# Node and gate stages of a graph-attention kernel as one program by blocks; the experts' POOL and VectorE programs written out

## The chip, the cores and the metric

The kernel runs on one core of one Trainium2 chip. The core has five engines that each take their own stream of instructions in order: TensorE (PE; matrix products and transposes), VectorE (DVE), ScalarE (ACT), GpSimd (POOL; here mostly DMAs whose addresses come from a list of indices, so gathers and scatters) and SyncE (SP; plain DMAs). They wait for each other by semaphores. The metric is the time of one execution on the device in microseconds (us).

## What is computed

One layer of a graph network on 6250 nodes of 256 features and 200,000 edges, and then a layer of eight experts of which each node uses two. Cut to what matters, with `ln` a layer norm without parameters:

```python
h = ln(x)                                             # 6250 x 256
q, k, v = split(h @ W_qkv.T + b_qkv)                  # 8 heads of 32
att = softmax over the edges into a node of (q[dst] * k[src]).sum(-1) / sqrt(32)
agg = segment_sum(att * v[src], dst)                  # 6250 x 256
x = x + agg @ W_ff.T + b_ff

xn = ln(ln(x)) * gamma + beta                         # the second ln has its own eps
logits = xn @ Wr + br                                 # 8 experts
top_vals, top_idx = top_k(logits, 2)
w = softmax(top_vals)
for e in range(8):
    y_e = gelu(xn @ W1[e] + b1[e]) @ W2[e] + b2[e]    # 256 -> 512 -> 256
    x = x + y_e * (weight of e for this node, 0 where it was not chosen)
```

## The kernel before

Nodes are held in 49 blocks of 128 rows. The program has stages, each an `nc.Block`, with a barrier between two of them: projections (q, k, v of all nodes, written to tables in DRAM), edges (`phase_attention`), nodes (`phase_node`, L1018), gate (`phase_gate`, L1279) and experts (`phase_experts`, L1510). Inside a stage each engine has its own program, in the order in which it is written; nothing reorders it.

**Edges.** POOL gathers key/value rows by index (L731); the sums come out in SBUF as `core.acc`, for each block 8 sums of exponentials and the 256 sums of the values. SP loads two small rows per batch; VectorE's scans wait for them.

**Nodes.** SP loads the parameters. Then seven rounds of seven blocks. VectorE makes reciprocals of the sums, POOL multiplies the values by them into `n_o` (L1110) and adds `b_ff` to the rows of x (L1116), TensorE transposes `n_o`, ScalarE copies that to SBUF (`n_oT`), TensorE multiplies by W_ff, VectorE adds product and x into the place of the old sums (L1139) and normalizes each row twice: moments (L1150, L1154), reciprocal (L1156), scaling (L1163). The result goes to `z_table` in DRAM. TensorE transposes it, ScalarE applies gamma and beta while it copies (L1212), and TensorE multiplies by `Wr` to the logits. x of a round is loaded by one DMA of SP when the buffer of the round before is free. After the first round's `z` SP also issues the weights of all eight experts, 8 MB.

**Gate.** On the logits of all 49 blocks at once VectorE finds the two largest by some fifty small instructions, each of which waits for the one before. TensorE counts, with a product by a triangle of ones, which place each (node, expert) gets in a list sorted by expert; each expert's list is rounded up to pairs of 128 places (56 pairs in all). Then seven rounds: TensorE multiplies the gate by `b2`, VectorE adds that to the output rows, SP writes these to `out`, and POOL copies 14 columns of indices (L1348, L1350) and scatters 14 times 128 records (node, weight) into `place_table` in DRAM (L1355). These scatters can start only when the places are known, and those only when all counts are.

**Experts.** `place_table` is read back as `places`. For each pair of 128 places POOL copies two columns of indices (L1548), gathers two times 128 rows of `z_table` (L1552), copies the two columns of the pair three earlier (L1560), and scatters that pair's two times 128 rows with addition into `out` (L1565). The second copy and a scatter wait until the scatters before have landed (`added`). TensorE transposes the rows (L1617), VectorE applies gamma and beta, TensorE forms the hidden layer (L1631), ScalarE the Gelu, TensorE the output (L1639), VectorE multiplies by the weight. POOL's and VectorE's programs are loops of two pairs per step, TensorE's and ScalarE's are a loop per expert.

## Time and profile before

| | |
|---|---|
| median of 3 runs | 3211.4 us (3209.68 to 3213.65) |
| the profiled execution | 3207.23 us |
| its span, first to last instruction | 3205.4 us |
| PE busy | 2726.8 us, 85% of the span |
| VectorE busy | 2301.4 us, 72% |
| POOL busy | 2083.8 us, 65% |
| ScalarE busy | 1966.1 us, 61% |

The profile is one execution on the chip. Busy time is that of the instructions themselves; waits, register work and the issue of plain DMAs count as idle. An average over the span mixes stages with different limits, so the stages have to be read apart. PEclk is the clock that TensorE was granted, as a share of 2.4 GHz: 0.50 is its lower level of 1.2 GHz. A row of waits gives the engine and line that waited, whom it waited for, how long in all and how many times. "issue" is time in which an engine waited for nothing that the profile shows.

### The profile page before, as it was taken

Reading aid. Unit: us, or ns where it says so; the run is one execution under the profiler, and the core shown is the slowest. Engines: PE = TensorE matmul, PEld = TensorE weight load, DVE = VectorE, ACT = ScalarE, POOL = GpSimd, SP = SyncE. Lnnn points to the kernel's source line nnn. Section 1 sums busy time; section 2 is a strip of 40 time slices with the busy share of each in tenths; the row PEclk is TensorE's granted clock in tenths of the full one; section 3 lists DMA queues with packets and bytes.
Section 4 is the critical chain, followed back from the end, with each engine's and each line's share of the span. In section 5 each row is a group of like instructions: output and inputs, shape, how many; then the busy total and the mean of one; then the engine's idle time right before and its main releaser. Section 6 shows DMA issues by size and latency. Waiting matters only on the chain. (4 is left out here: it accounts for less than half of the span.)

```text
span 3205.4 us, 55687 instructions
## 1 busy us (share of the span) xinstructions
PE 2726.8 (85%) x12452; PEld 2071.5 (65%) x12452; DVE 2301.4 (72%) x5106; ACT 1966.1 (61%) x6060; POOL 2083.8 (65%) x2242
## 2 busy tenths in 40 slices
PE   8979999989999999989899999988757670799998
PEld 5557667667766776667677776766435530677776
DVE  7769999999999999999999999998535530222222
ACT  1168888888888888888888888887322210222222
POOL 1067777777777777777777777777123156576776
PEclk9989999999999999999999999999666655899999
DMA  5667777777777777777777777777342120233332
GB/s 174 143 199 214 213 214 214 212 213 214 214 214 214 214 214 215 213 214 214 213 213 215 214 214 214 214 213 197 65 153 69 52 70 12 53 60 60 59 60 35
DMA packets 239726, 528.37 MB, mean 165 GB/s; under 512 B 61994, under 2 KB 120484, under 8 KB 239333
## 3 DMA queue, kind: packets, MB, share of 16 engines
q0 software_dynamic: 158528, 464.24, 52.4%
q1 hardware_dynamic: 74261, 54.14, 5.9%
q10 hardware_dynamic: 6672, 6.95, 0.7%
q8 instruction: 107, 1.75, 0.2%
q14 instruction: 158, 1.29, 0.1%
HBM read 485.01 MB, written 43.82 MB: 165 GB/s over the span
## 5 line engine op out<-in xcount | busy, mean ns | idle before, releaser
L731 POOL DMA_INDIRECT a_kv_ring<-kv_table,a_meta x1664 | 1585.9, 953 | 616.1 <-issue 450.7
L879 PE MATMUL a_total<-a_kv_ring,a_onehot 128*128 128x264 f32 x3328 | 945.1, 408 | 153.0 <-DVE a_total L826 138.6
L863 PE MATMUL a_q_edge<-acc,a_onehotT 128*128 x3328 | 893.4, 391 | 35.5 <-DVE a_prod L747 20.2
L879 PEld LDWEIGHTS a_total<-a_kv_ring,a_onehot 128*128 128x128 f32 x3328 | 576.8, 193 | 278.1 <-DVE a_kv_ring L814 160.4
L863 PEld LDWEIGHTS a_q_edge<-acc,a_onehotT 128*128 128x128 f32 x3328 | 586.8, 191 | 235.2 <-issue 172.0
L747 DVE TENSOR_TENSOR a_prod<-a_q_edge,a_kv_ring 128x512 f32<-128x512 f32 x832 | 567.9, 683 | 171.7 <-DVE a_att L756 90.5
L950 ACT ACTIVATE a_onehot<-iota_bf,a_meta 128x128 f32<-128x128 bf16 x1664 | 576.0, 402 | 9.9 <-DMA a_meta<-meta_table 9.9
L814 DVE TENSOR_TENSOR a_kv_ring<-a_p,a_kv_ring 128x512 f32<-128x512 f32 x832 | 563.3, 678 | 18.0 <-ACT a_p L991 17.4
L756 DVE TENSOR_REDUCE a_att<-a_prod 128x16 f32<-128x512 f32 x832 | 558.1, 671 | 0.4
L969 ACT COPY acc<-a_total 128x264 f32 x832 | 314.7, 378 | 384.2 <-PE a_total L879 345.7
L960 ACT ACTIVATE a_onehot<-a_onehot,ones 128x256 f32<-128x256 f32 x832 | 434.0, 522 | 0.1
L971 ACT ACTIVATE a_total<-a_total,keep 128x264 f32<-128x264 f32 x831 | 385.7, 464 | 0.0
L934 ACT COPY a_onehotT<-a_tp 128x256 f32<-128x256 f32 x832 | 308.3, 371 | 31.1 <-PE a_tp L850 28.2
L850 PE MATMUL a_tp<-ident,a_onehot 128*128 128x128 f32 x1664 | 320.0, 274 | 2.1 <-ACT a_onehot L960 2.1
L850 PEld LDWEIGHTS a_tp<-ident,a_onehot 128*128 128x128 f32 x1664 | 235.8, 142 | 88.5 <-ACT a_onehot L960 3.2
L1654 ACT ACTIVATE e_hT<-e_hp,b 128x256 f32<-128x256 f32 x224 | 104.6, 473 | 305.7 <-PE e_hp L1631 305.5
L1589 DVE TENSOR_SCALAR e_xnT<-e_tp,gamma,beta 128x256 f32<-128x256 f32 x112 | 55.7, 539 | 304.7 <-PE e_hp L1631 218.9
L1565 POOL DMA_INDIRECT out<-e_y,e_node_out x112 | 178.7, 1596 | 68.4 <-DVE e_y L1601 38.2
L1631 PE MATMUL e_hp<-e_xnT,w 128*128 128x256 f32 x896 | 204.4, 382 | 0.0
L1639 PE MATMUL e_yp<-w,e_hT 128*128 128x256 f32 x896 | 202.5, 379 | 0.0
L1639 PEld LDWEIGHTS e_yp<-w,e_hT 128*128 128x128 f32 x896 | 170.2, 190 | 23.1
L1631 PEld LDWEIGHTS e_hp<-e_xnT,w 128*128 128x128 f32 x896 | 167.2, 192 | 20.7
(245 smaller groups left out, 2393.7 us busy)
## 6 DMA issues: line engine op xcount, KB each, us to landing
a_kv_ring<-kv_table,a_meta POOLq DMA_INDIRECT x1664, 3.7
kv_table<-p_kv SPq DMA_DIRECT2D x49, 256.0 KB, 2.3
w<-in_W SPq DMA_DIRECT2D x2, 4096.0 KB
a_begins<-begins_table SPq DMA_DIRECT2D x104, 64.5 KB, 3.8
n_x<-in_x SPq DMA_DIRECT2D x7, 896.0 KB, 5.1
z_table<-n_ln SPq DMA_DIRECT2D x49, 128.0 KB, 1.7
out<-acc SPq DMA_DIRECT2D x7, 896.0 KB, 4.1
p_x_t<-in_x ACTq DMA_DIRECT2D x6, 896.0 KB, 5.7
```

Source lines behind the costliest of these rows:

```text
L731: pool.indirect_dma_start(kv_ring[:, 2 * slot + u, :], None, d["kv_table"], bass.IndirectOffsetOnAxis(ap=meta[:, c, 2 * n + u:2 * n + u + ...
L747: dve.tensor_tensor(prod[:, n % 2, :].rearrange("p (u k) -> p u k", u=2), q_edge[slot % 3][:, :].rearrange("p (u k) -> p u k", u=2), kv_ri ...
L756: dve.tensor_reduce(att[:, c, n * 2 * HEADS:(n + 1) * 2 * HEADS], prod[:, n % 2, :].rearrange("p (g k) -> p g k", k=DH), X, ALU.add).then_ ...
L814: dve.tensor_tensor(v, p.unsqueeze(3).to_broadcast([P, 2, HEADS, DH]), v, ALU.mult).then_inc(pv_done, 1)
L850: mm = pe.transpose(tp[s % 2][:, u * P:(u + 1) * P], onehot[:, (c * STEPS + s) % RING_STEPS, u, :], core.ident[:, :])
L863: mm = pe.matmul(q_edge[(c * STEPS + s) % 3][:, u * D:(u + 1) * D], onehotT[:, s % 2, u, :], core.acc[:, bass.ds(blk * W + (W + HEADS), D) ...
L879: mm = pe.matmul(total[:, 0:W], onehot[:, slot, u, :], kv_ring[:, 2 * slot + u, D - HEADS:2 * D], start=False, stop=True, skip_group_check ...
L950: ins = act.activation(onehot[:, slot, u, :], core.iota_bf[:, :], ACT.Abs, scale=-1.0, bias=receiver[:, u:u + 1])
L960: act.activation(onehot[:, slot, :, :], onehot[:, slot, :, :], ACT.Relu, scale=-1.0, bias=core.ones[:, 0:1]).then_inc(onehot_done, 1)
L971: act.activation(total[:, 0:W], total[:, 0:W], ACT.Copy, scale=core.keep[:, bass.ds(at(STEPS, n - LAG), 1)]).then_inc(kept, 1)
L1631: mm = pe.matmul(hp[c][:, 0:PAIR], core.w1[:, e, k, c * P:(c + 1) * P], xnT[:, k, :], start=(k == 0), stop=(k == KC - 1))
L1639: mm = pe.matmul(yp[half][:, 0:D], hT[:, c, half * P:(half + 1) * P], core.w2[:, e, c, :], start=(c == 0), stop=(c == HC - 1))
```

## The change

**Nodes and gate become one stage**, written out over the 49 blocks, one step each, with the gate done on groups of blocks (`SIZES`) inside the same stream of instructions. o is formed by VectorE; `b_ff` comes in by a third product of one row; the two layer norms become one set of moments with a corrected epsilon; ScalarE forms `z` with one instruction per block; gamma goes into `wr`, beta into the router's bias. SP loads x block by block into eight slots, and writes each block's output rows and `z` by DMAs of their own.

```diff
+SIZES = (3, 4, 7, 7, 7, 7, 7, 4, 3)
...
+REGION = 2 * -(-ROWS // PAIR)
+COLUMNS = (EXPERTS - 1) * REGION + 2 * (PAIRS - EXPERTS + 1)
```

**Fixed regions.** `place_table` gets a region of 50 columns of 128 places for each expert, so a node's place is known as soon as its own group's counts and those of the groups before are. POOL scatters the records of a group as soon as that group's places are there. At the end VectorE works out which columns of the regions make up the 112 places that the experts use, POOL gathers these with one DMA, and the weights are formed from the difference of the two logits that each record holds.

```diff
+                for t in range(GROUPS_OF):
+                    pool.wait_ge(placed, t + 1)
+                    for n in range(FIRST_OF[t], LAST_OF[t] + 1):
+                        for r in range(TOP):
+                            pool.indirect_dma_start(d["place_table"],
+                                                    bass.IndirectOffsetOnAxis(ap=place_i[:, n, r:r + 1], axis=0),
+                                                    record[:, n, r, :], None).then_inc(scattered, 16)
+                pool.wait_ge(source_done, 1)
+                pool.wait_ge(scattered, 16 * TOP * BLOCKS)
+                pool.indirect_dma_start(taken[:, :, :].rearrange("j p k -> j (p k)"), None,
+                                        d["place_table"].rearrange("(j p) k -> j (p k)", p=P),
+                                        bass.IndirectOffsetOnAxis(ap=source_i[0:PLACES, 0:1], axis=0)
...
+                for n in range(XSLOTS):
+                    load_x(n)
+                for n in range(END):
+                    if n < BLOCKS:
+                        write_out(n)
+                    if n + XSLOTS < BLOCKS:
+                        load_x(n + XSLOTS)
+                    for q in pairs_at(n, 2):
+                        for m in ROW_PAIRS[q][2]:
+                            write_z(m)
+                    if n == 24:
+                        sp.dma_start(core.b2[:, :, :], d["b2"].partition_broadcast(P)).then_inc(core.b2_in, 16)
+                    if n in (28, 34):
+                        load_expert(sp, core, d, 0 if n == 28 else 1)
...
+                for n in range(END):
+                    if n < BLOCKS:
+                        node_rows(n)
+                    if n + 2 < BLOCKS:
+                        normalized(n + 2)
+                    if n < BLOCKS:
+                        moments(n)
+                        aggregate(n)
+                    if n == 0:
+                        constants()
+                    if n == 1:
+                        router_bias()
+                    if n - 1 in LAST_OF:
+                        scales(LAST_OF.index(n - 1))
+                    for t in groups_at(n, 3):
+                        gate(t)
+                map_places()
+                fill_places()
...
+                for n in range(END):
+                    for q in pairs_at(n, 3):
+                        turn_rows(q)
+                    if n < BLOCKS:
+                        project(n)
+                    if n + 1 < BLOCKS:
+                        turn_outputs(n + 1)
+                    if n == 0:
+                        small()
+                    for t in groups_at(n - 1, 3):
+                        positions(t)
+                    for q in pairs_at(n, 3):
+                        route(q)
+                pe.wait_ge(last_done, 1)
```

In the node stage `pairs_at` and `groups_at` only say at which step of a block an earlier pair of blocks or group has its turn.

**Weights and small inputs.** The transposed W_ff stays in SBUF and is not written to DRAM and read back. The other parameters, and the emptying of `place_table`, go into the projections: after the eighth block SP issues ten DMAs, where it wrote one table before. The weights of experts 0 and 1 are issued at steps 28 and 34 of the node stage, those of experts 2 to 7 at the start of the expert stage, and TensorE waits for an expert's weights before its loop. `b2` is loaded to all partitions at step 24.

**Experts.** The order of POOL's and VectorE's work is kept but written out pair by pair, so that indices are read where they lie and the copies go; the scatter of half a pair waits for that half alone. VectorE reads the pair's expert into a register, adds `b2`, and then multiplies by the weight; the bank of TensorE's output is free after the addition (`yp_used`).

```diff
-                sp.wait_ge(places_in, 16)
+                for e in range(2, EXPERTS):
+                    load_expert(sp, core, d, e)
...
+                def gather(T):
+
+                    if T >= 1:
+                        pool.wait_ge(rows_in, 32 * T)
+                        pool.wait_ge(tp_done, T)
+                    at = 2 * T if T < PAIRS else 0
                     for half in range(2):
                         pool.indirect_dma_start(rows[:, half, :], None, d["z_table"],
-                                                bass.IndirectOffsetOnAxis(ap=node_in[:, 0, half:half + 1], axis=0),
+                                                bass.IndirectOffsetOnAxis(ap=places[:, at + half, 0:1], axis=0),
...
+                def add(T):
+
+                    if T >= 1:
+                        pool.wait_ge(added, 32 * T)
                     for half in range(2):
+                        pool.wait_ge(y_done, 2 * T + half + 1)
                         pool.indirect_dma_start(d["out"],
-                                                bass.IndirectOffsetOnAxis(ap=node_out[:, 0, half:half + 1], axis=0),
-                                                y[:, 1 - c, half, :], None, bounds_check=last_node, oob_is_err=False,
-                                                compute_op=ALU.add).then_inc(added, 16)
-
...
-                batches(pool, pair, PAIRS, 3, before=4)
+                                                bass.IndirectOffsetOnAxis(ap=places[:, 2 * T + half, 0:1], axis=0),
+                                                y[:, T % 2, half, :], None, bounds_check=last_node,
+                                                oob_is_err=False, compute_op=ALU.add).then_inc(added, 16)
+
...
-                        need(dve, yp_done, at(2, half + 2))
-                        need(dve, added, at(32, -32))
-                        wait_here(dve, core)
-                        weight = places[:, bass.ds(at(2, half), 1), 1].bitcast(F32)
-                        dve.tensor_scalar(y[:, c, half, :], yp[half][:, 0:D], weight, None, ALU.mult
+                        dve.wait_ge(yp_done, 2 * T + half + 2)
+                        if T >= 2:
+                            dve.wait_ge(added, 32 * (T - 1))
+                        row = y[:, T % 2, half, :]
+                        dve.tensor_tensor(row.unsqueeze(1), yp[half][:, 0:D].unsqueeze(1),
+                                          core.b2[:, bass.ds(e, 1), :], ALU.add).then_inc(yp_used, 1)
+                        dve.wait_ge(yp_used, 2 * T + half + 3)
+                        dve.tensor_scalar(row, row, places[:, 2 * T + half, 1:2].bitcast(F32), None, ALU.mult
                                           ).then_inc(y_done, 1)
-
...
+                    pe.wait_ge(core.w_in, 32 * (e + 1))
                     with pe.Fori(lo, hi) as T:
...
-                            pe.wait_ge(y_done, T * 2 + half + 1)
+                            pe.wait_ge(yp_used, T * 2 + half + 1)
```

**Edges.** Two loads of SP count on one semaphore instead of two, so VectorE's scans wait once.

```diff
                     sp.dma_start(begins[:, c, :], d["begins_table"][bass.ds(at(BATCH), BATCH), :].unsqueeze(1)
                                  .to_broadcast([BATCH, HEADS, P + 1])).then_inc(begins_in[c], 16)
...
-                        need(dve, begins_in[c], 16 * (rounds + 1))
+                        need(dve, begins_in[c], 32 * (rounds + 1))
...
-                        need(dve, rows_in[c], 16 * (rounds + 1))
```

What this does to the instructions, at three places. First POOL, from the end of the node stage to the end of the first round of the gate (before); `g_place_now` and `g_record_now` are the copied indices and records.

```order
L1116 TENSOR_TENSOR n_x<-n_x,n_b_ff 128x256 x7
L103 REGISTER_ALU
L103 COMPARE_AND_BRANCH
L1062 UNCONDITIONAL_BRANCH
L1334 UNCONDITIONAL_BRANCH
L1336 IOTA g_iota 128x8
L1338 IOTA g_diag 128x128
L1339 IOTA g_node 128x49
L1348 COPY g_place_now<-place 128x14
L1350 COPY g_record_now<-record 128x28
L1355 DMA place_table<-g_record_now,g_place_now 14336x2 x14
```

And the same engine now, from the edges' end to the experts; `g_place_i` are the places of all blocks, `g_taken` the gathered columns.

```order
L1148 UNCONDITIONAL_BRANCH
L1150 IOTA g_rank_i 128x8
L1151 IOTA g_base_i 128x8
L1152 IOTA g_diag 128x128
L1153 IOTA g_node_i 128x49
L1154 IOTA g_column_i 128x1
L1155 IOTA g_pair_i 1x56
L1161 DMA place_table<-g_record,g_place_i 57344x2 x98
L1166 DMA g_taken<-place_table,g_source_i 112x256
```

The work on o and x, the copies and the loop are gone from POOL; its 98 scatters stand in a row, and each group's first waits for the places of its group.

Second VectorE in the node stage: the last round in the unrolled end of the loop before (`n_ln` the normalized rows, `n_yp` the products).

```order
L1150 BN_STATS n_stats<-acc 128x6 x7
L1154 BN_AGGR n_mv<-n_stats 128x2 x7
L1156 RECIPROCAL n_rstd<-n_std 128x7
L1163 TENSOR_SCALAR n_ln<-acc,n_mv,n_rstd 128x256 x7
L1169 TENSOR_TENSOR logits<-n_lp,n_br 128x56
L1139 TENSOR_TENSOR acc<-n_yp,n_x 128x256 x7
L1129 TENSOR_SCALAR n_inv_l<-acc 128x56
L1131 RECIPROCAL n_inv_l<-n_inv_l 128x56
L1150 BN_STATS n_stats<-n_ln 128x6 x7
L1154 BN_AGGR n_mv<-n_stats 128x2 x7
L1156 RECIPROCAL n_rstd<-n_std 128x7
L1163 TENSOR_SCALAR n_ln<-n_ln,n_mv,n_rstd 128x256 x7
```

And now, from the last instructions of one block on: a step of one block has four instructions, and behind the last block of a group's rows stand the instructions of that group's gate (`g_top` the largest logit, `g_mask` which expert it is).

```order
L1198 TENSOR_TENSOR acc<-n_yp,n_x 128x256
L1190 TENSOR_TENSOR n_o<-acc,n_inv_l 128x256
L1202 BN_STATS n_stats<-acc 128x6
L1206 BN_AGGR n_mv<-n_stats 128x2
L1253 TENSOR_TENSOR g_logits<-n_lp,n_br 128x56
L1258 TENSOR_REDUCE g_top<-g_logits 128x7
L1259 TENSOR_TENSOR g_key<-g_logits,g_top 128x56
L1261 TENSOR_TENSOR g_key<-g_key,g_rank 128x56
L1262 TENSOR_REDUCE g_best<-g_key 128x7
L1263 TENSOR_TENSOR g_mask<-g_key,g_best 128x56
L1266 SCALAR_TENSOR_TENSOR g_left<-g_mask,g_logits 128x56
L1258 TENSOR_REDUCE g_top<-g_left 128x7
```

What were instructions of seven blocks each, and a gate over all blocks in a stage behind them, is now interleaved block by block; the forming of o (L1190) came from POOL.

Third POOL in the expert stage, two pairs in the middle (before), where `e_rows` are gathered rows and `e_y` the weighted outputs.

```order
L1548 COPY e_node_in<-e_places 128x2
L1552 DMA e_rows<-z_table,e_node_in 128x256 x2
L1560 COPY e_node_out<-e_places 128x2
L1565 DMA out<-e_y,e_node_out 6272x256 x2
L1548 COPY e_node_in<-e_places 128x2
L1552 DMA e_rows<-z_table,e_node_in 128x256 x2
```

And now, from its first instruction.

```order
L1515 MEMSET e_rows 128x512
L1525 DMA e_rows<-z_table,places 128x256 x8
L1535 DMA out<-e_y,places 6272x256 x2
L1525 DMA e_rows<-z_table,places 128x256 x2
L1535 DMA out<-e_y,places 6272x256 x2
L1525 DMA e_rows<-z_table,places 128x256 x2
```

The copies of indices between the DMAs are gone, the order of gathers and scatters is as before.

## Rows read from the trace of the kernel before

**Rows 1.** Stages: length, busy of PE, PEld, DVE, ACT, POOL, granted clock, DMA share, GB/s
```profile
0.00:2334.00 2334.00, 2087.10 (x9694) 1568.71 (x9694) 2046.36 (x4396) 1779.19 (x5615) 1601.73 (x1689) 0.98 0.71 203
2334.00:2558.00 224.00, 150.50 (x588) 112.55 (x588) 104.68 (x378) 59.98 (x163) 62.77 (x98) 0.65 0.30 97
2558.00:2727.20 169.20, 63.95 (x150) 29.81 (x150) 40.45 (x108) 13.30 (x52) 98.18 (x115) 0.50 0.13 39
2727.20:3205.40 478.20, 425.21 (x2020) 360.42 (x2020) 109.88 (x224) 113.60 (x231) 321.07 (x340) 0.97 0.33 55
```

**Rows 2.** Timeline, node stage's start: start, us, engine, line, operation, count, idle before
```profile
2338.01 0.43 SPq L1086 DMA_DIRECT2D n_x<-in_x  x1
...
2342.53 4.35 PE L1238 MATMUL n_o_tp<-ident,n_o 128*128 128x128 f32 x14 [9.02 <-POOL n_o L1110]
...
2343.28 0.82 ACT L1199 COPY n_oT<-n_o_tp 128x256 f32<-128x256 f32 x2 [9.27 <-PE n_o_tp L1238]
...
2346.68 3.58 PE L1245 MATMUL n_yp<-n_wffT,n_oT 128*128 128x256 f32 x9
```

**Rows 3.** Waits, 2260 to 2560 us: who waited for whom, total us, times, longest
```profile
POOL n_x L1116 <- DMA n_x<-in_x: 70.4, 6, 32.7
```

**Rows 4.** Timeline, end of the node stage and the gate's small instructions
```profile
2535.84 5.98 PE L1263 MATMUL n_lp<-n_wr,n_xnT 128*128 128x8 f32 x28
...
2541.99 2.38 DVE L1150 BATCH_NORM_STATS2 n_stats<-n_ln 128x6 f32<-128x256 f32 x7
...
2546.06 1.11 PE L1255 MATMUL n_z_tp<-ident,n_ln 128*128 128x128 f32 x4 [4.24 <-DVE n_ln L1163]
...
2576.70 0.21 DVE L1491 CAST g_place_i<-g_place 128x98 int32<-128x98 f32 x1
...
2576.95 0.21 DVE L1492 TENSOR_SCALAR g_place_i<-g_place_i 128x98 int32<-128x98 int32 x1
```

**Rows 5.** Groups from 2150 us on: count | busy us, mean ns | idle before
```profile
L1355 POOL DMA_INDIRECT place_table<-g_record_now,g_place_now x98 | 95.4, 973 | 33.4 <-issue 27.7 <-POOL g_record_now L1350 5.7
...
L731 POOL DMA_INDIRECT a_kv_ring<-kv_table,a_meta x88 | 83.7, 951 | 26.8 <-issue 22.9 <-PE a_total L879 4.0
...
L971 ACT ACTIVATE a_total<-a_total,keep 128x264 f32<-128x264 f32 x63 | 29.2, 464 | 0.0
```

**Rows 6.** Timeline, start of the expert stage, POOL and TensorE
```profile
2727.30 0.52 POOL L1538 MEMSET e_rows<- 128x512 f32 x1 [9.73 <-POOLq L1333]
...
2742.11 5.35 PE L1631 MATMUL e_hp<-e_xnT,w 128*128 128x256 f32 x16
...
2751.18 3.62 PE L1631 MATMUL e_hp<-e_xnT,w 128*128 128x256 f32 x16
...
2758.53 3.62 PE L1631 MATMUL e_hp<-e_xnT,w 128*128 128x256 f32 x16
```

**Rows 7.** Timeline of POOL, one period in the middle of the expert stage
```profile
2963.87 1.07 POOL L1552 DMA_INDIRECT e_rows<-z_table,e_node_in  x1 [0.88 <-POOL e_node_in L1548]
...
2965.25 1.03 POOL L1552 DMA_INDIRECT e_rows<-z_table,e_node_in  x1 [0.31 <-DMA out<-e_y,e_node_out]
...
2966.28 0.19 POOL L1560 COPY e_node_out<-e_places 128x2 int32 x1
...
2967.35 1.63 POOL L1565 DMA_INDIRECT out<-e_y,e_node_out  x1 [0.88 <-DVE e_y L1601]
...
2969.29 1.57 POOL L1565 DMA_INDIRECT out<-e_y,e_node_out  x1 [0.30 <-issue]
...
2971.95 1.08 POOL L1552 DMA_INDIRECT e_rows<-z_table,e_node_in  x1 [0.89 <-POOL e_node_in L1548]
```

**Rows 8.** Chain that ended last, expert stage: start, us, what
```profile
2977.43 3.75 DMA out<-e_y,e_node_out
...
2981.45 2.84 DMA e_rows<-z_table,e_node_in
```

**Rows 9.** Timeline of TensorE at a change of expert
```profile
2952.02 0.65 PE L1617 MATMUL e_tp<-ident,e_rows 128*128 128x128 f32 x4 [1.26 <-DMA e_rows<-z_table,e_node_in]
```

More of the change, by code:

```diff
@@ L95, in need @@
         eng.wait_ge(sem, count)
-def rounds(eng, first, second):
-    first(0)
-    first(1)
-    second(0)
-    with eng.Fori(0, ST - 2) as i:
-        first(i + 2)
-        second(i + 1)
-    second(ST - 1)
 def tensors(nc, stack):
@@ L634, in _ @@
                         copy_keep(n - 43)
-def batches(eng, body, total, after, before=2, unroll=2):
-    loops = (total - before - 2) // unroll
-    def peeled(B):
-        body(lambda k, off=0: k * B + off, B // unroll, B % unroll, B)
-    for B in range(before):
-        peeled(B)
-    with eng.Fori(0, loops) as i:
-        for c in range(unroll):
-            body(lambda k, off=0: i * (unroll * k) + ((before + c) * k + off), i + before // unroll, c, None)
-    for B in range(before + unroll * loops, total + after):
-        peeled(B)
 def has(B, n, off):
@@ new lines, in phase_node @@
+        own_pair = sb("g_own_pair", [1, PAIRS], F32)
+        before = sb("g_before", [P, P], BF16)
+        ones = sb("g_ones", [P, P], BF16)
+        keep = sb("g_keep", [P, EXPERTS, MOST + 1], F32)
+        logits = sb("g_logits", [P, MOST, EXPERTS], F32)
+        left = sb("g_left", [P, MOST, EXPERTS], F32)
+        key = sb("g_key", [P, MOST, EXPERTS], F32)
+        mask = sb("g_mask", [P, 2, MOST, EXPERTS], F32)
+        top = sb("g_top", [P, 2, MOST], F32)
+        best = sb("g_best", [P, MOST], F32)
@@ new lines, in phase_node @@
+        jump = sb("g_jump", [P, 3, EXPERTS], F32)
+        source = sb("g_source", [P, 1], F32)
+        source_i = sb("g_source_i", [P, 1], I32)
+        later = sb("g_later", [1, PAIRS, EXPERTS], F32)
+        expert = sb("g_expert", [1, PAIRS], F32)
+        taken = sb("g_taken", [PLACES, P, 2], I32)
+        ids = sb("g_ids", [PLACES, P], F32)
+        gaps = sb("g_gaps", [PLACES, P], F32)
+        lead = sb("g_lead", [P, 5, PLACES], F32)
+        inv_bank = ps("n_inv_l", [P, 512], F32)
+        inv_l = inv_bank[:, 0:BLOCKS * HEADS].rearrange("p (n h) -> p n h", h=HEADS)
@@ new lines, in phase_node @@
+        iotas, made, turned_small, small_done, b1_copied = (core.sem("n_" + n) for n in (
+            "iotas", "made", "turned_small", "small_done", "b1_copied"))
+        chosen_done, pos_done, placed, last_done, count_done, source_done = (
+            core.sem("g_" + n) for n in ("chosen", "pos", "placed", "last", "count", "source"))
+        scattered, taken_in, ids_done, gaps_done, ids_tp, gaps_tp, lead_done, exp_done = (
+            core.sem("g_" + n) for n in ("scattered", "taken", "ids", "gaps", "ids_tp", "gaps_tp", "lead", "exp"))
@@ L1458, in _ @@
-                dve.tensor_tensor(key[:, :, :], mask[:, 0, :, :], over_experts(part[:, 0, :]), ALU.mult)
-                then(dve.tensor_tensor(left[:, :, :], mask[:, 1, :, :], over_experts(part[:, 1, :]), ALU.mult))
-                then(dve.tensor_tensor(gate[:, :, :], key[:, :, :], left[:, :, :], ALU.add))
-                for r in range(TOP):
-                    dve.tensor_copy(core.record[:, :, r, 0], node[:, :])
-                    dve.tensor_copy(core.record[:, :, r, 1].bitcast(F32), part[:, r, :])
@@ L1498, in body, with inverses @@
-                def body(t):
-                    need(dve, tp_done, t * SB)
-                    dve.tensor_copy(w_now[:, :, :], gate[:, bass.ds(t * SB, SB), :]).then_inc(w_now_done, 1)
-                    for j in range(SB):
-                        n = t * SB + j
-                        dve.wait_ge(bp_done, n + 1)
-                        y = core.acc[:, bass.ds(n * W + HEADS, D)]
-                        dve.tensor_tensor(y, bp[j % 2][:, 0:D], y, ALU.add).then_inc(y_done, 1)
-                in_rounds(dve, body)
+                def inverses(lo, hi):
+                    l = core.acc[:, lo * W:hi * W].rearrange("p (n w) -> p n w", w=W)[:, :, 0:HEADS]
+                    then(dve.tensor_scalar(sums[:, lo:hi, :], l, 1e-30, None, ALU.max))
+                    then(dve.reciprocal(inv_l[:, lo:hi, :], sums[:, lo:hi, :]))
@@ new lines, in constants @@
+                def constants():
+                    dve.wait_ge(iotas, 6)
+                    dve.tensor_copy(rank[:, :], rank_i[:, :])
+                    dve.tensor_copy(base[:, :], base_i[:, :])
+                    dve.tensor_copy(own_column[:, :], column_i[:, :])
+                    dve.tensor_copy(own_pair[:, :], pair_i[:, :])
+                    dve.tensor_scalar(before[:, :], diag[:, :], 0.0, None, ALU.is_gt)
+                    dve.memset(ones[:, :], 1.0)
+                    dve.memset(keep[:, :, 1:], 1.0)
+                    dve.memset(keep[:, :, 0:1], 0.0)
+                    for r in range(TOP):
+                        dve.tensor_copy(record[:, :, r, 0], node_i[:, :])
+                    then(dve.memset(chosen[:, :, :], 0.0))
```

826 lines of the change are left out of this document (371 added, 455 removed).

## The prediction

> **What bounds the kernel now.** I read the stages first [rows 1]: busy time of each engine in the four stretches that the barriers separate. Projections and edges take 2334.0 us of the 3205.4 us span, the node stage 224.0, the gate stage 169.2, the experts 478.2. Only the last three are rewritten, 871.4 us together. None of them is filled by an engine: in the node stage TensorE is busy 150 of 224 us at a mean granted clock of 0.65, in the gate stage POOL 98 of 169, in the expert stage TensorE 425 of 478. So it is chains and queues that count, and I read the timelines of these stretches.
>
> Node stage: TensorE's first work starts 8.5 us after the barrier [rows 2], and later x loads queue behind 8 MB of expert weights; POOL waited for x six times, 70.4 us in all and 32.7 in one piece [rows 3]. Gate stage: 98 scatters of one POOL instruction each, 0.97 us busy with 0.28 of "issue" ahead of it (27.7 us over 98) [rows 5], some 1.27 from start to start; busy and idle time together are 128.8 of the 169.2 us. Expert stage: the third pair follows the second after 7.35 us, TensorE's own time [rows 6], but once the scatters have begun the period is POOL's: gather to gather 2963.87 to 2971.95, 8.08 us [rows 7]. In it are 1.07 + 1.03 for two gathers, 1.63 + 1.57 for two scatters, gaps of 0.3, and two copies of indices that cost about 1.1 us each until the next DMA starts (2966.28 to 2967.35; 2970.86, the end of the second scatter, to 2971.95).
>
> **The change, part by part.** Projections and edges keep their instructions and order on TensorE and ScalarE. VectorE loses one of two waits on 104 scans, which the trace does not show as idle time; SP gets ten small DMAs in place of one after the eighth block. At 0.43 us of issue each [rows 2] that is 4 us on SP, hidden because seven buffers of key/value rows stand between it and VectorE. If that cover failed it would cost those 4 us. I take 0, from 0 to +4.
>
> Node and gate, start: the parameter loads are gone, since they now land during the projections; what comes first is a reciprocal of four blocks' sums, then the first products. The old 8.5 us become about 7.5 until the first block's sum is formed (6 to 9).
>
> Node and gate, loop: 49 steps, one block each. VectorE now forms o itself and has four instructions of 256 columns or less per step: three at 0.34 (2.38 us for 7) and a small one, with waits 1.4 us. TensorE and ScalarE form a longer chain. In a plain step the two transposes take 0.75 us until the copy starts (2342.53 to 2343.28), the copy 0.41, and three matmuls (two products, and the bias by a one-row matmul) 0.40 each at the low clock (3.58 us for 9) [rows 2]; with 0.1 for the hand-over that is 2.46 us. In the 25 of the 49 steps in which a pair of earlier blocks is also normalized, transposed and routed, ScalarE forms two rows after the copy, 0.46 each [rows 5], TensorE transposes the second of them (0.4; four take 1.11) and only then goes on to its products: 2.46 + 0.93 + 0.4 is about 3.7 us with overlaps. The routing matmuls, 0.21 each [rows 4], fit in while ScalarE works. Six times in the loop (groups 0 to 5) VectorE stops to do a gate: 23 small instructions, 0.25 us from one to the next [rows 4], and 0.6 for two matmuls in between, 6.3 us. TensorE is one step ahead, about 2.5 us plus hand-overs, so some 3.5 us of each gate reach the chain. Behind the gate stand VectorE's own sums of the next blocks; TensorE and through it ScalarE wait for them.
>
> At the low clock: 25 x 3.7 + 24 x 2.46 + 6 x 3.5 = 172 us. With TensorE's parts halved (plain 1.65, pair 2.7) it is 128, and VectorE at 1.4 would not yet bind. The old node stage had a mean granted clock of 0.65 with TensorE busy two thirds of the time [rows 1]; the new loop has about the same share, so I take three tenths at the high level: 158 us, with 128 and 172 as ends. POOL needs 14 x 1.27 = 17.8 us per group of seven blocks, which take 22 to 26, so it does not pile up.
>
> Node and gate, tail: when the last block is summed, gate 6 is still to do (6.3 us), and groups 6, 7 and 8 with 14 + 8 + 6 scatters follow on POOL without a gap: 28 x 1.27 = 35.6. Then 1.5 until the last has landed, one gather of the places (1.07 to issue, and 2.84 from issue to use [rows 8]), and some sixteen small instructions on VectorE and ScalarE at 0.25: 6.3 + 35.6 + 1.5 + 3.9 + 4 = 51 us (45 to 58). So 7.5 + 158 + 51 = 216.5 in place of 393.2: 176.7 less. The old stalls on x go with it: x is loaded eight blocks ahead, and of the weights only two experts' 1 MB pieces come during the loop. Before, 32.7 us of waiting went behind 8 MB, so 1 MB is an estimated 4 us of queue, against eight steps of cover.
>
> The matmuls and VectorE sums that brought b2 into the output are gone with the gate stage. In their place VectorE adds b2 in the expert stage: per pair a register load and two more instructions. They hide in VectorE's idle time, which is large there: 110 us busy of 478 [rows 1].
>
> Experts: the load of the places and POOL's first copies fall out of the 14.8 us between the memset and the first product (2727.30 to 2742.11): 12.7, with 0.1 ahead of the memset 12.8. Per pair POOL needs 1.07 + 1.03 + 1.63 + 1.57 and four gaps of 0.3, 6.5 us, less than TensorE's 7.35, which becomes the bound. The next scatter must wait until the one before has landed, 3.75 us after issue [rows 8]: 1.63 + 0.3 + 3.75 = 5.7, also inside. A price that POOL's bound hid is TensorE's change of expert: at 2952.02 its matmuls had stood 1.26 us, though the period is otherwise POOL's [rows 9]. I take 1.26 for each of seven changes, 8.8 us, though it may be 0 to 2 each. Before, the stage is 14.9 to the first product, 9.07 for the first pair (2742.11 to 2751.18), 54 x 8.08 = 436.3, and so 17.9 of end. After: 12.8 + 9.07 + 54 x 7.35 + 8.8 + 17.9 = 445.5, which is 32.7 less. The weights of experts 2 to 7 now load beside the first pairs; at an estimated 4 us per MB they are in long before the 51 us of expert 0 are over. They may slow the first gathers by a few us in all.
>
> Sum: 2334.0 + 216.5 + 445.5 = 2996.0 us of span, 209.4 less than 3205.4. The profiled execution took 3207.2 and the median of the runs is 3211.4; the difference taken from the median gives **3002 us**.
>
> A rule that speaks against the change: now 98 scatters run beside a busy VectorE. The rows do not show that this hurts: the edge stage's gathers on POOL take 0.951 us each [rows 5] while VectorE is busy 88% of the time [rows 1], and the scatters 0.973. The Trainium skill (SBUF — State Buffer, "SBUF: two separate sides") says that while VectorE runs an instruction in a two-port mode, POOL is locked out of the port pair that both use and cannot write its DMA descriptors; by that rule the scatters would stretch and the sum would be that of the third rival below. No row of this case shows a VectorE instruction in such a mode.
>
> **The rivals.** (1) The experts keep POOL's period. If each wait ahead of a POOL DMA costs what the copy did, the period stays about 8.08 and 54 x 0.73 = 39.4 us come back, less the 8.8 of the changes of expert, which POOL would hide again: 3033. For it: gaps of 0.9 stand after each copy [rows 7]. Against: the second DMA of each couple starts 0.3 after the first, and the copies themselves are gone. (2) The loop's steps are longer than I count, because TensorE, ScalarE and VectorE hand over more often: at 4.5 us a step instead of 3.2 it is 220 us and the time 3065. (3) POOL's scatters each wait out one VectorE instruction of 0.34: 28 x 0.34 = 9.5 us on the tail, 3012; in the loop 14 x 1.61 = 22.5 per group is just hidden. (4) The change does not overlap what it says: the first scatters go out only when the loop ends, and 70 of them, 70 x 1.27 = 89 us, follow it: 3091. Against it: POOL's only wait is for its group's places. (5) Slower: TensorE stays at its low level in the expert stage. Its first pair there has 5.35 us for 16 products against 3.62 later [rows 6], and at 0.40 a matmul a pair would take 14 to 15 us. Half of the 56 pairs at that price, 29 x 7.3 = 212, would eat the gain; all of them give about 3400. Against it: the granted clock was 0.97 over the stage even with POOL's pauses [rows 1].
>
> **How the numbers follow.** Forecast with its bounds (2955 to 3028): 0.62. Rival 1: 0.13. Rival 2: 0.13. Rival 3: 0.06, inside the range. Rival 4: 0.04. Rival 5: 0.02. The range goes from 3002 - 30 (loop at the high clock) - 20 (start, tail, changes of expert at their low ends) = 2952 to 3002 + 14 + 7 + 30 = 3053, and so takes in rival 1 but half of rival 2 at most. A measurement of this kernel tells 0.2% from no change, 6.4 us. Faster 0.97, same 0.01, slower 0.02.
>
> **What would show it.** Right: the stretch between the edges and the memset of the expert rows lasts 200 to 235 us; POOL's scatters start some 35 us into it, pause between groups, and run without a pause at its end; the expert pairs follow each other in 7.35 us with TensorE's matmuls closed up, and POOL waits for TensorE. Wrong: scatters with gaps above 0.3 inside a group, a step of more than 4 us in the loop, 8 us between pairs, or a granted clock of 0.5 during the experts.

## The result and the profile after

The changed kernel takes 3068.1 us (median of 4 runs, 3053.7 to 3071.6), the kernel before 3210.6 in the same comparison. The ratio is 0.955 (95% interval 0.952 to 0.958): 142 us or 4.5% faster. The forecast was 3002 with a range of 2952 to 3053. The direction was right, the size was not: 209 us were forecast, 142 came.

The profiled execution took 3066.8 us with a span of 3065.0. Its stages, by the same view as [rows 1]: length, busy time and instructions of TensorE, its weight loads, VectorE, ScalarE and POOL, granted clock, DMA share, GB/s. The rows are the stages up to the end of the edges, then of the new stage its start (to the first block's sum), loop (to the last block's sum) and tail, then the experts.

```profile
0.00:2349.00 2349.00, 2089.59 (x9694) 1572.44 (x9694) 2046.39 (x4396) 1779.16 (x5615) 1611.99 (x1691) 0.98 0.71 202
2349.00:2354.70 5.70, 3.96 (x9) 2.08 (x10) 4.89 (x12) 0.37 (x1) 0.73 (x6) 0.50 0.56 159
2354.70:2575.70 221.00, 200.43 (x658) 129.03 (x658) 90.26 (x357) 56.72 (x127) 67.72 (x70) 0.60 0.42 95
2575.70:2631.30 55.60, 9.41 (x47) 7.26 (x47) 20.84 (x101) 6.29 (x12) 28.05 (x30) 0.53 0.07 17
2631.30:3065.00 433.70, 414.14 (x2020) 364.70 (x2020) 143.79 (x336) 113.49 (x231) 300.58 (x227) 0.98 0.42 75
```

Against the terms of the sum:

| part | forecast, us | measured, us | difference |
|---|---|---|---|
| to the end of the edges | 2334.0 | 2349.0 | +15.0 |
| start of the new stage | 7.5 | 5.7 | -1.8 |
| loop over the blocks | 158 | 221.0 | +63.0 |
| tail | 51 | 55.6 | +4.6 |
| experts and end | 445.5 | 433.7 | -11.8 |
| span | 2996.0 | 3065.0 | +69.0 |

So one term, the loop, holds nearly all of the miss, a second one was taken as unchanged (the edges), and the experts gave more than forecast. In the row of the loop TensorE is busy 200 of 221 us at a granted clock of 0.60. It is bound by TensorE, not by a chain of hand-overs, as I had put it.

TensorE's timeline, two steps in the middle of the loop (start, us, line, operation, instructions). The second is a plain one; the line left out in the first is a pair's routing:

```profile
2466.53 1.92 PE L1422 MATMUL n_yp<-wffT,n_oT 128*128 128x256 f32 x4
2468.38 1.22 PE L1423 MATMUL n_yp<-b_ff,ones 1*128 1x256 f32 x2
2469.53 0.69 PE L1413 MATMUL n_o_tp<-ident,n_o 128*128 128x128 f32 x2
...
2470.72 2.05 PE L1422 MATMUL n_yp<-wffT,n_oT 128*128 128x256 f32 x4
2472.70 1.22 PE L1423 MATMUL n_yp<-b_ff,ones 1*128 1x256 f32 x2
2473.85 0.69 PE L1413 MATMUL n_o_tp<-ident,n_o 128*128 128x128 f32 x2
```

The program has two products with W_ff and one with `b_ff` per block, and the trace has four instructions and two. The four hold TensorE for 1.98 us (2470.72 to 2472.70), the two of the bias for 1.15 (to 2473.85). A product of fp32 is two instructions here. By line over the loop (some records are missing: 49 blocks would make 196 and 98):

```profile
L1422 PE MATMUL n_yp<-wffT,n_oT 128*128 128x256 f32 x192 | 84.4, 586 | 5.6 <-ACT n_oT L1361 5.1
L1423 PE MATMUL n_yp<-b_ff,ones 1*128 1x256 f32 x96 | 50.0, 615 | 0.0
...
L1464 PE MATMUL n_lp<-g_chosen,g_before 128*128 128x56 bf16 (+2 forms) x6 | 1.3, 220 | 5.9 <-DVE g_upto L1270 5.7
```

The last of these rows shows what the gates cost TensorE: it stood idle 5.9 us ahead of their first product in the six that lie in the loop.

### The profile page after: what moved, and what is told of

Its sections match the earlier page's. It is cut to its first block and busy times, and to the rows that moved or that the text cites. A ratio compares the mean times of both kernels' runs of the same rounds, so it can differ in the third digit from the quotient of the medians.

```text
span 3065.0 us, 53539 instructions
## 1 busy us (share of the span) xinstructions
PE 2717.5 (89%) x12426; PEld 2075.5 (68%) x12426; DVE 2306.2 (75%) x5201; ACT 1956.0 (64%) x5986; POOL 2009.1 (66%) x2023
## 5 line engine op out<-in xcount | busy, mean ns | idle before, releaser
L724 POOL DMA_INDIRECT a_kv_ring<-kv_table,a_meta x1664 | 1595.2, 959 | 619.4 <-issue 452.9
L1161 POOL DMA_INDIRECT place_table<-g_record,g_place_i x98 | 94.8, 967 | 173.1 <-DVE g_place_i L1283 145.4
L1535 POOL DMA_INDIRECT out<-e_y,places x112 | 180.1, 1608 | 38.8 <-issue 32.9
```

The lines of the kernel that those rows point to most:

```text
L724: pool.indirect_dma_start(kv_ring[:, 2 * slot + u, :], None, d["kv_table"], bass.IndirectOffsetOnAxis(ap=meta[:, c, 2 * n + u:2 * n + u + ...
```

## The experiments

All are read by the stage that they change; times of the whole are given against 3068.1 us for the changed kernel or 3206 to 3211 for the kernel before (its medians beside these runs).

**The bias product out of the loop** (e1_bias_on_vector)

```diff
+                def with_bias(n):
+                    dve.wait_ge(x_in[n % XSLOTS // 2], ...)
+                    dve.tensor_tensor(x_t[:, n % XSLOTS, :], x_t[:, n % XSLOTS, :], core.b_ff[:, :], ALU.add
+                                      ).then_inc(s["xb"], 1)
...
-                    pe.matmul(yp[n % 2][:, 0:D], core.ones[0:1, :], core.b_ff[:, :], start=False, stop=True
-                              ).then_inc(s["yp"], 1)
```

> The changed kernel, but b_ff is added to x by VectorE one block ahead, and the one-row product in the loop is gone. Theory A (the loop is bound by TensorE's own instructions; an fp32 product is two of them, so the bias product holds TensorE 1.15 us per block at the low clock and about 0.6 at the high one): the 221 us from the first block's sum to the last fall by 49 x 0.6 to 49 x 1.15, that is by 29 to 56, and the time is 3012 to 3039. Theory B (the loop is bound by the chain of hand-overs through VectorE): VectorE has one more instruction of 0.42 us per block, the loop stays at 221 or gets up to 20 longer, 3065 to 3088.

Measured: 3009.2 us (3005.1 to 3012.4), 59 less. The gain is the loop's: 161 us where it was 221, in the row of its stretch.

```profile
2354.60:2515.60 161.00, 121.61 (x560) 95.21 (x560) 105.55 (x406) 56.67 (x126) 68.86 (x70) 0.75 0.55 129
```

Theory A holds, with 60 us even a little beyond its upper end of 56 and a time just under its 3012. The 98 instructions that went do not explain all of it: their busy time was 50 us and TensorE's fell by 79. The granted clock rose as well, from 0.60 to 0.75, though TensorE now had fewer instructions. Theory B falls: VectorE has 49 instructions more and the loop is shorter.

**The same product over 128 rows** (e2_bias_128_rows). The instructions on TensorE stay the same in number, order and columns; only the rows that the product contracts (sums over) go from 1 to 128. For this `b_ff` is loaded to all 128 partitions, during the projections.

```diff
-                    pe.matmul(yp[n % 2][:, 0:D], core.ones[0:1, :], core.b_ff[:, :], start=False, stop=True
+                    pe.matmul(yp[n % 2][:, 0:D], share[:, :], core.b_ff[:, :], start=False, stop=True
...
+                dve.memset(share[:, :], 1.0 / P).then_inc(shared, 1)
```

> The changed kernel, but the bias product contracts 128 rows (ones divided by 128, times b_ff on all partitions) where it contracted one. Instructions, order and columns on TensorE are the same. Theory C (what TensorE's array does in the loop decides the granted clock, and rows that stand empty count as little): the mean granted clock of the loop rises from about 0.60 to 0.8 or more, the loop falls from 221 to 150 to 180 us and the time to 2995 to 3030. Theory D (the clock goes by whether TensorE waits, which stays the same): clock about 0.60, 3068 within 10.

Measured: 3001.6 us (2999.8 to 3003.4), 67 less than the changed kernel. The loop's row and the same two lines of TensorE, 2352 to 2511 us:

```profile
2352.00:2511.00 159.00, 124.62 (x658) 99.66 (x658) 89.52 (x357) 56.89 (x127) 67.96 (x70) 0.93 0.55 131
```

```profile
L1425 PE MATMUL n_yp<-wffT,n_oT 128*128 128x256 f32 x192 | 56.5, 420 | 5.7 <-ACT n_oT L1364 5.1
L1426 PE MATMUL n_yp<-b_ff,n_share 128*128 128x256 f32 x96 | 31.3, 411 | 0.0
```

658 instructions as before, but a granted clock of 0.93 in place of 0.60, and a TensorE that is busy 125 us in place of 200. Theory C's numbers came, theory D falls: TensorE is idle more now than it was (34 of 159 us, before 21 of 221), and the clock is higher. The kernel is some 8 us faster than the one without that product.

**How many rows, and what is in them** (e7_128_rows_of_zeros, e9_bias_32_rows). Both edits are against e2. In e7 the operand `share` has ones in one row and zeros in 127, in e9 there are 32 rows (ones divided by 32); `b_ff` is loaded to all partitions in both.

```diff
-                dve.memset(share[:, :], 1.0 / P).then_inc(shared, 1)
+                then(dve.memset(share[:, :], 0.0))
+                dve.memset(share[0:1, :], 1.0).then_inc(shared, 1)
```

```diff
-                    pe.matmul(yp[n % 2][:, 0:D], share[:, :], core.b_ff[:, :], start=False, stop=True
+                    pe.matmul(yp[n % 2][:, 0:D], share[0:32, :], core.b_ff[0:32, :], start=False, stop=True
```

> As the kernel with the 128-row bias product, but 127 of the 128 rows of the weights are zeros and the first is ones; the moving operand is still b_ff on all 128 partitions. If the rows that are contracted decide the clock, whatever is in them: mean clock of the loop about 0.93, loop 159 us, time 2998 to 3005. If what the array multiplies decides it, zeros are as little as empty rows: clock about 0.60, loop about 220 us, time 3055 to 3072.

> As the kernel with the 128-row bias product, with 32 rows (ones divided by 32). Mean clock of the loop was 0.60 with one row and 0.93 with 128. If the rows of this one product weigh in by their number, the clock lies between, 0.65 to 0.80, the loop at 175 to 205 us and the time at 3018 to 3050. If any product of more than one row does: 0.93 and 2997 to 3003. If nearly all 128 rows are needed: 0.60 and 3055 to 3072.

Measured: 2997.3 us with zeros, 3055.3 with 32 rows. The loops' rows, first e7, then e9:

```profile
2348.60:2507.70 159.10, 124.74 (x660) 99.76 (x659) 89.72 (x358) 56.84 (x127) 67.72 (x70) 0.93 0.56 132
```

```profile
2346.00:2562.50 216.50, 192.02 (x658) 124.71 (x658) 90.00 (x358) 56.72 (x127) 67.70 (x70) 0.63 0.38 96
```

Zeros in 127 rows of `share` make no difference (0.93 and 159 us as with ones); how many rows the product has does. 32 of 128 give little more than one (0.63 and 0.60), and the times are not apart (3053.1 and 3057.6 us, beside 3053.7 to 3071.6 for the changed kernel). Of the three expectations of e9 the third came: a weight in proportion to the number of rows falls (it was to give a loop of 175 to 205 us), and so does that any product of more than one row is enough. That 32 rows have the low clock also shows that it was not the load of `b_ff` to all partitions that lifted it. Numbers of rows between 32 and 128 were not run.

**The experts' POOL program alone, in the kernel before** (e3_before_new_pool). It also has the edge stage's two loads on one semaphore.

```diff
-                    pool.tensor_copy(node_in[:, 0, :], places[:, bass.ds(first, 2), 0]).then_inc(staged_in, 1)
...
-                    pool.tensor_copy(node_out[:, 0, :], places[:, bass.ds(at(2, -6), 2), 0]).then_inc(staged_out, 1)
...
+                for T in range(PAIRS + 3):
+                    if T <= PAIRS:
+                        gather(T)
+                    if T >= 3:
+                        add(T - 3)
```

> The kernel before with two edits that lie in stages of their own: the experts' POOL program written out without the copies of indices (VectorE's loop and b2 stay as they were), and the two small loads of the edge stage on one semaphore. Experts: if POOL's copies set the period, the stage goes from 478.2 us to 437 to 448 (54 pairs at 7.35); if each wait ahead of a POOL DMA costs what the copy did, it stays at 478. Edges: theory E (the one semaphore lengthens the edge stage): it ends at 2343 to 2349 us as in the changed kernel; rival (it has no part in it): 2334 within 2. Time 3168 to 3181 without and 3180 to 3195 with E.

Measured: 3166.3 us, ratio 0.986 (0.984 to 0.988). The stages:

```profile
0.00:2337.40 2337.40, 2086.58 (x9694) 1569.94 (x9694) 2047.06 (x4396) 1777.14 (x5615) 1604.55 (x1689) 0.98 0.71 203
2337.40:2560.20 222.80, 149.71 (x588) 111.80 (x588) 104.50 (x378) 60.15 (x163) 62.76 (x98) 0.66 0.30 98
2560.20:2729.30 169.10, 63.94 (x150) 29.78 (x150) 40.69 (x108) 13.33 (x52) 98.19 (x115) 0.50 0.13 39
2729.30:3164.40 435.10, 415.27 (x2020) 364.93 (x2020) 109.80 (x224) 113.59 (x231) 298.34 (x227) 0.97 0.37 60
```

The experts fall from 478.2 to 435.1 us by this edit alone, just under the 437 that was expected, and the changed kernel's 433.7 is the same but for the load of the places. VectorE's two extra additions of `b2` per pair, which only the changed kernel has, cost nothing that can be seen. Rival 1 falls. What the copies cost and what the loop around them cost is not told apart. The edges end at 2337.4, 3.4 later than before and 11.6 earlier than in the changed kernel. That is in neither of the two expected ranges; the larger part of the 15 us does not come from the semaphore.

**All scatters behind the loop** (e4_scatters_late)

```diff
-                    pool.wait_ge(placed, t + 1)
+                    pool.wait_ge(placed, GROUPS_OF)
```

> The changed kernel, but POOL's first scatter waits for the places of the last group, so all 98 follow the loop. If the overlap is worth what the row of a scatter says, 70 more scatters at 1.27 us stand on the path: 3068 + 89 = 3157. If scatters beside the loop hold up VectorE or TensorE (a shared port, DMA queues), the loop shortens from 221 us by what they cost there, by 10 or more, and the time is below 3147.

Measured: 3162.6 us (one run), 94 more. The loop and the tail:

```profile
2352.90:2570.30 217.40, 198.14 (x658) 126.04 (x658) 90.19 (x357) 56.77 (x127) 0.00 (x0) 0.61 0.30 96
2570.30:2726.40 156.10, 9.40 (x47) 7.26 (x47) 20.77 (x101) 6.30 (x12) 96.08 (x100) 0.51 0.04 7
```

With no scatter beside it the loop takes 217.4 us where it took 221.0, and the tail grows by 100.5 (70 scatters at 1.27 us are 89, and POOL starts 19.4 us behind the last block's sum in place of 6.8, with the last group's places). The overlap is worth some 94 us. What it costs VectorE and TensorE is 3.6 us at most by these two executions, and that is not clear of noise: the four of the changed kernel lie 18 us apart.

**Where the edges' time went** (e5_before_shifted, e8_before_tables_moved). Two variants of the kernel before, whose instructions stay the same: in e5 all tiles of the edge stage lie 3696 bytes further up in SBUF, in e8 the tables in DRAM are declared as in the changed kernel.

```diff
+        core.pad = sb("pad", [P, 924], F32)
```

```diff
-                            ("place_table", (P * PLACES, 2), I32), ("ends_table", (VPAD + 1, 3), F32),
+                            ("place_table", (448 * P, 2), I32), ("ends_table", (VPAD + 1, 3), F32),
```

> The kernel before with one unused tile of 3696 bytes per partition in front of the running sums, so that these and all tiles of the edge stage lie as far up in SBUF as in the changed kernel. No instruction differs. So far the edge stage's 1664 gathers took 953 and 955 ns each in the two runs with the old layout (gathers' stretch 2092 and 2095 us) and 959 to 962 in the four with the new one (2101 to 2107). Theory F (where the tiles lie in SBUF costs POOL 6 to 9 ns per gather): 959 to 962 ns, stretch 2101 to 2107, time 3218 to 3225. Rival (it comes with the new programs or tables, or by chance): 953 to 955 ns, 3204 to 3215.

> The kernel before with its tables in DRAM declared as in the changed one: the table of places has 57344 rows (it still uses 14336), and the table of W_ff stands last, so the tables behind them lie elsewhere. No instruction differs but in addresses. Gathers of the edge stage so far: 953 to 955 ns each in the kernel before and its variants, 959 to 962 in the changed kernel and its variants. Theory G (where the tables lie in DRAM costs POOL 5 to 9 ns per gather): 959 to 962 ns, gathers' stretch 2101 to 2107 us, time 3214 to 3222. Rival (it comes with the longer programs of the other engines, or something else): 953 to 955 ns, 2091 to 2095 us, 3203 to 3211.

Measured: 3205.9 and 3205.4 us, beside 3206.3 and 3206.8 for the kernel before (ratios 1.000, 0.999 to 1.001, and 1.000, 0.999 to 1.001). POOL's gathers in the edge stage, in the kernel before, in e5, in e8 and in the changed kernel (count | busy us, mean ns | idle):

```profile
L731 POOL DMA_INDIRECT a_kv_ring<-kv_table,a_meta x1664 | 1585.9, 953 | 616.1 <-issue 450.7 <-DMA a_meta<-meta_table 109.4 <-PE a_total L879 56.1
```

```profile
L731 POOL DMA_INDIRECT a_kv_ring<-kv_table,a_meta x1664 | 1588.1, 954 | 616.3 <-issue 450.4 <-DMA a_meta<-meta_table 109.6 <-PE a_total L879 56.4
```

```profile
L731 POOL DMA_INDIRECT a_kv_ring<-kv_table,a_meta x1664 | 1590.6, 956 | 616.7 <-issue 459.0 <-DMA a_meta<-meta_table 109.4 <-PE a_total L879 48.2
```

```profile
L724 POOL DMA_INDIRECT a_kv_ring<-kv_table,a_meta x1664 | 1595.2, 959 | 619.4 <-issue 452.9 <-DMA a_meta<-meta_table 112.5 <-PE a_total L871 54.0
```

POOL's stream of gathers is without a pause, 0.30 us from one to the next, so it sets the length of the edge stage up to the last gather; the stage's end follows 70 to 77 us later in all these runs. In the changed kernel a gather is some 0.6% longer in the mean: 1595.2 us of busy time over the 1664, against 1585.9 in the kernel before. The place in SBUF does not explain that: e5 has the old value. For the tables in DRAM it stays open. The time of e8 is the old one, but its gathers lie half way, 1590.6 us, and their stretch of 2096.9 us (167.7 to 2264.6) is in neither of the two expected ranges.

**The best version** (e6_128_rows_split_groups): the 128-row product, and the second last group of seven as a group of four and one of three.

```diff
-SIZES = (3, 4, 7, 7, 7, 7, 7, 4, 3)
+SIZES = (3, 4, 7, 7, 7, 7, 4, 3, 4, 3)
```

> The changed kernel with the 128-row bias product and with the groups (3, 4, 7, 7, 7, 7, 4, 3, 4, 3), so that the second last seven are two groups and POOL gets their places two to three steps sooner. If POOL's row of scatters sets the tail (it idled 8.1 us ahead of that group in the run with 128 rows): the stretch from the last block's sum to the experts' memset falls from 54 us to 46 to 50, time 2993 to 2998. If VectorE's extra gate (some 6 us of small instructions) holds up the steps instead: 3002 to 3008.

Measured: 2993.7 us (2993.1 to 2994.5), ratio to the kernel before 0.934 (0.932 to 0.935). Loop and tail:

```profile
2349.30:2514.20 164.90, 129.43 (x664) 103.84 (x662) 98.11 (x406) 57.14 (x128) 70.00 (x73) 0.90 0.53 126
2514.20:2558.60 44.40, 8.95 (x44) 6.99 (x43) 16.50 (x78) 6.19 (x12) 25.76 (x28) 0.53 0.10 27
```

Both readings came true at once, against e2: the tail fell from 54.2 to 44.4 us, and the loop, with one more gate in it and a clock of 0.90 for 0.93, grew from 159.4 to 164.9. Together that is 4 us less; of the other 4 in the total, 2.4 are the edges, which ended that much sooner in this execution.

## Why the prediction was wrong, and where it was right

**The loop, the step that failed.** The prediction counted "three matmuls (two products, and the bias by a one-row matmul) 0.40 each at the low clock (3.58 us for 9)". The 9 in that row of [rows 2] are instructions, and I took one for a product. It is half of one: the node stage before had 98 products with W_ff and 196 instructions of that line, as the row by line over its stage shows.

```profile
L1245 PE MATMUL n_yp<-n_wffT,n_oT 128*128 128x256 f32 x196 | 53.3, 436 | 16.5 <-DVE acc L1139 16.5
```

Nor was 0.40 the price at the low clock: the timeline that I read was cut off in that group's middle, and the clock changed in it (0.50 up to 2349 us, a mean of 0.84 in the 2 us behind). At the low level the four instructions take 1.98 us, 0.50 each, and the bias's two 1.15. So a plain step is 1.98 + 1.15 + 1.15 (transposes and the copy, 2473.85 to 2475.00) = 4.3 us where I had 2.46, and a step with a pair of rows 5.5 to 5.9 where I had 3.7. The prediction had named a step of more than 4 us as a sign of being wrong. With 24 plain steps and 25 of a pair that is some 247 us at the low clock. With my three tenths at the high level, for which e2's 159 us stand, the loop is an estimated 221 in place of 158, and the forecast 3065. That this meets the measured 221.0 is in part luck: with the two tenths that were granted the same sum gives 229. The Trainium skill (FP8 and Floating Point Precision, "TensorE Precision Notes") says that true fp32 makes four passes through the array; at 256 columns and 2.4 GHz that is an estimated 0.43 us per product, and the trace agrees. In TensorE's timeline of e2, at the high level, two products take 0.86 us until the next starts:

```profile
2427.88 1.03 PE L1425 MATMUL n_yp<-wffT,n_oT 128*128 128x256 f32 x4
2428.74 0.59 PE L1426 MATMUL n_yp<-b_ff,n_share 128*128 128x256 f32 x2
```

**The clock.** I assumed three tenths of the loop at the high level; 0.60 is two tenths, so this was near. What I did not see is that the bias product itself held it there; why the number of its rows does so, the runs don't show. With that product over one row the mean was 0.60, over 32 rows 0.63, without it 0.75, over 128 rows 0.93. TensorE's busy share doesn't order these cases: it was 91% of the loop at 0.60 and 78% at 0.93, though a slower clock by itself makes instructions longer and the share larger. In the changed kernel TensorE even worked from 2448.3 to 2474.5 us without a pause, at a granted clock of 0.50 throughout. The change pays for one row of 128 with a slower clock for everything around it.

**Rival 2** gave 4.5 us a step and 3065 us, and 3068 was measured with 4.5 us a step (221 over 49). Its number was right and its reason was not: TensorE waits only 21 of the 221 us, and e1, which gives VectorE more and TensorE less, is shorter. Of the 3.5 us per gate that I put on the chain, TensorE shows one (5.9 over six).

**The edges.** I took 0, from 0 to +4, and it was +15 in the profiled execution; in the profiles of the six variants of the changed kernel the edges ended at 2340.3 to 2347.4 us, 6 to 13 later than before. The ten small DMAs cost nothing: up to the 33rd block everything lies 0.1 us from the times of before. The 15 us lie in three places. The first gather starts 3.4 later (170.7 for 167.3): a load of SP came one step of the projections, 2.7 us, later, and in the six variants the first gather starts at 166.7 to 168.5. The stretch of the gathers is 9.4 longer, as every gather takes some 0.6% more. And 2.2 come behind the last gather. A gather took 953 to 956 ns in the kernel before and its three variants, and 959 to 962 in the changed kernel and its six, by one profile of each. The semaphore (e3) and the place in SBUF (e5) are not the cause; the tables' places in DRAM (e8, 956 ns) may be a part of it; what the rest is, stays open. Rows of before could not have told it, but a change that touches every stage's surroundings deserved a wider bound than 4 us.

**The experts.** The period is TensorE's, as forecast: 7.35 us. POOL now waits for TensorE, and TensorE waits for rows only twice, both before the first pair's products. The waits of the stage (us in total, times, longest):

```profile
POOL e_rows L1525 <- PE e_tp L1588: 69.7, 53, 6.0
...
PE e_tp L1588 <- DMA e_rows<-z_table,places: 17.1, 2, 12.1
```

TensorE's timeline, the second pair and the start of the third, closed up:

```profile
2652.67 0.60 PE L1588 MATMUL e_tp<-ident,e_rows 128*128 128x128 f32 x4
2653.11 3.62 PE L1603 MATMUL e_hp<-e_xnT,w 128*128 128x256 f32 x16
2656.56 3.62 PE L1611 MATMUL e_yp<-w,e_hT 128*128 128x256 f32 x16
2660.01 0.60 PE L1588 MATMUL e_tp<-ident,e_rows 128*128 128x128 f32 x4
2660.45 3.62 PE L1603 MATMUL e_hp<-e_xnT,w 128*128 128x256 f32 x16
```

The 8.8 us for seven changes of expert were a misreading of [rows 9]: that pause was TensorE waiting for rows that POOL brought late, so it went with POOL's period. The other 3 us are the end of the stage. Rival 5 did not come: the clock is 0.98 over the stage.

**Start and tail.** The tail was right within its range (55.6 for 51, of 45 to 58), the start came out just under its own (5.7 for 7.5, of 6 to 9). The row of scatters is what the tail is made of: the group of the last seven starts at 2582.5 us, and the gather of the places behind 28 scatters at 2621.9. POOL's timeline, the loop's first scatter and then the tail's first two and the gather:

```profile
2390.11 1.01 POOL L1161 DMA_INDIRECT place_table<-g_record,g_place_i  x1 [40.20 <-DVE g_place_i L1283]
...
2582.51 0.97 POOL L1161 DMA_INDIRECT place_table<-g_record,g_place_i  x1 [18.86 <-DVE g_place_i L1283]
2583.78 0.97 POOL L1161 DMA_INDIRECT place_table<-g_record,g_place_i  x1 [0.30 <-issue]
...
2621.86 0.96 POOL L1166 DMA_INDIRECT g_taken<-place_table,g_source_i  x1 [4.07 <-DMA place_table<-g_record,g_place_i]
```

Rivals 3 and 4 fall with the same rows and e4: a scatter takes 0.97 us beside the loop and without it, and the first six go out from 2390 on, 41 us into the stage.

## What to carry to other kernels

Before a count is multiplied by a duration, hold the count of a line against the program: if 98 products make 196 rows, the unit of the view is not the unit of the sum, and a row that a window cuts off gives no mean at all. A stage with many engines on a chain should also be summed per engine: TensorE's own instructions alone, 49 times and at their right price, would have shown that it is the bound. And a product that adds a bias through one row of the array is not only paid for by its own time: where the granted clock is low although TensorE is busy, fill the rows (here it took a constant operand and the bias on all partitions, and gave 67 us) or take the product out (59 us).

## What the runs showed of the hardware that I had not expected

- The granted clock of a loop in which TensorE was busy 91% of the time stayed at a mean of 0.60, between the levels of 1.2 and 2.4 GHz. The same 658 instructions with one of the products over 128 rows in place of one had 0.93; zeros in 127 of the 128 rows had 0.93 too; 32 rows had 0.63. For 26 us of the first of these loops TensorE had no pause at all, at 0.50.
- A scatter of 128 records costs POOL 0.97 us, whether VectorE and TensorE work on the loop beside it or not (967 ns with 70 of the 98 beside the loop, 970 with all behind it).
- The same gather instruction in the same stage took 953 to 956 ns in four kernels and 959 to 962 in seven others that differ from them elsewhere (one profile of each). Without a pause between them, that was 9 us.
